# Pair reductions, a spaced scratch tile and a later layer-norm step in the cross stage of a decoder layer

## What was changed

The minimum is stored negated, so that the range, the scaled base and the bias each become a reduction over pairs of rows of `stat` (sum, product, sum). The reductions and the two-operand clamps between them go through `spaced`, a tile in which two of every three numbers are used. A row of `stat` holds the rounding constant from the start. The layer norm's last operation moves from behind its statistics to the end of VectorE's turn, after the second peaks and `normalise`.

```diff
--- before.py
+++ after.py
@@ -219,29 +219,37 @@
 
 
 MAX, MIN, SCALE, INV, BASE, LOW, HIGH, TMP = range(8)
-BIAS = LOW
+BIAS, NEG_MIN, SHIFT = LOW, MIN, HIGH
+
+
+def row_pair(a, m, o):
+
+    return a[:, m:o + 1:o - m, :].rearrange("p m (a b) -> p a b m", b=2)
 
 
 def group_range(dve, st, a, groups):
 
     dve.tensor_reduce(a[:, MAX, :], groups, AX.X, ALU.max)
-    st.did(dve.tensor_reduce(a[:, MIN, :], groups, AX.X, ALU.min))
-
-
-def group_bias(dve, st, a):
+    st.did(dve.tensor_reduce(a[:, NEG_MIN, :], groups, AX.X, ALU.min, negate=True))
+
+
+def group_bias(dve, st, a, spaced):
 
     def step(ins):
         st.did(ins)
         st.wait()
 
+    def in_pairs(m):
+        return a[:, m, :].rearrange("p (a b) -> p a b", b=2)
+
+    apart = spaced[:, :, 0:2]
     st.wait()
-    step(dve.tensor_tensor(a[:, TMP, :], a[:, MAX, :], a[:, MIN, :], ALU.subtract))
-    step(dve.tensor_scalar(a[:, SCALE, :], a[:, TMP, :], 1e-5, 1.0 / LEVELS, ALU.max, ALU.mult))
+    step(dve.tensor_reduce(apart, row_pair(a, MAX, NEG_MIN), AX.X, ALU.add))
+    step(dve.tensor_scalar(in_pairs(SCALE), apart, 1e-5, 1.0 / LEVELS, ALU.max, ALU.mult))
     step(dve.reciprocal(a[:, INV, :], a[:, SCALE, :]))
-    step(dve.scalar_tensor_tensor(out=a[:, TMP, :], in0=a[:, MIN, :], scalar=-1.0, in1=a[:, INV, :],
-                                  op0=ALU.mult, op1=ALU.mult))
-    step(dve.tensor_scalar(a[:, BASE, :], a[:, TMP, :], 0.0, LEVELS, ALU.max, ALU.min))
-    return dve.tensor_scalar(a[:, BIAS, :], a[:, BASE, :], MAGIC, None, ALU.add)
+    step(dve.tensor_reduce(apart, row_pair(a, NEG_MIN, INV), AX.X, ALU.mult))
+    step(dve.tensor_scalar(in_pairs(BASE), apart, 0.0, LEVELS, ALU.max, ALU.min))
+    return dve.tensor_reduce(in_pairs(BIAS), row_pair(a, BASE, SHIFT), AX.X, ALU.add)
 
 
 def group_steps(dve, st, a, groups):
@@ -756,6 +764,7 @@
     rows_in = k.rows_in
     with ExitStack() as own:
         level = [k.buffer(own, f"whole_level{j}", [TILES, P]) for j in range(2)]
+        spaced = k.buffer(own, "whole_spaced", [TILES // 2, 3])
         whole = [k.buffer(own, f"whole{j}", [TILES, P], BF16) for j in range(2)]
         whole_t = [k.buffer(own, f"whole_t{j}", [TILES, P], BF16) for j in range(2)]
         stat = [k.buffer(own, f"whole_stat{j}", [8, TILES]) for j in range(2)]
@@ -1160,12 +1169,14 @@
             dve.tensor_tensor(heads[j][:, :, :], all_heads[:, :, 0:XK], wide(total[:, :], XK), ALU.mult).then_inc(
                 heads_ready, 1)
 
-        def join(j, n, i):
+        def join_stats(j, n):
             dve.wait_ge(joined_ready, n + 1)
             dve.wait_ge(bias_added, n + 1)
             dve.tensor_tensor(joined[j][:, :], banks[:, V, 0:D], x_bias[j][:, :], ALU.add).then_inc(joined_read, 1)
             dve.wait_ge(joined_read, n + 2)
             norm_stats(k, dve, st, ln[j][:, 0:6], ln[j][:, 6:8], ln[j][:, 8:9], joined[j][:, :]).then_inc(cross_var, 1)
+
+        def join_norm(j, n, i):
             dve.wait_ge(cross_scale, n + 1)
             dve.wait_ge(k.cross_stored[j], 16 * i + 16)
             dve.tensor_scalar(crossed[j][:, :], joined[j][:, :], ln[j][:, 6:7], ln[j][:, 9:10],
@@ -1181,7 +1192,7 @@
             dve.wait_ge(steps_stored[j], 16 * i + 16)
             if not (isinstance(n, int) and n < 2):
                 dve.wait_ge(whole_ready, n - 1)
-            group_bias(dve, st, stat[j]).then_inc(scale_ready, 1)
+            group_bias(dve, st, stat[j], spaced).then_inc(scale_ready, 1)
 
         def clip(j, n):
             dve.wait_ge(rounded, n + 1)
@@ -1194,7 +1205,7 @@
             if more:
                 steps_of(1 - j, n + 1, i + 1 if prev else 0)
             if prev:
-                join(1 - j, n - 1, i)
+                join_stats(1 - j, n - 1)
             if more:
                 take_values(1 - j, n + 1)
             if more == 2:
@@ -1202,6 +1213,8 @@
             if more:
                 peaks(0, n + 1)
             normalise(j, n)
+            if prev:
+                join_norm(1 - j, n - 1, i)
 
         dve.wait_ge(k.begun, k.begins["cross"])
         dve.wait_ge(k.cross_loads, 16 * LOADS)
@@ -1209,6 +1222,7 @@
         dve.sem_inc(heads_ready, 1)
         for j in range(2):
             dve.memset(v_ones[j][:, :, XK:XK + 1], 1.0)
+            st.did(dve.memset(stat[j][:, SHIFT, :], MAGIC))
         range_of(0, 0, 0)
         steps_of(0, 0, 0)
         take_values(0, 0)
@@ -1216,7 +1230,8 @@
         peaks(0, 0)
         st.done(1, st.at)
         in_steps(step, dve, st, 2 * (5 + 6))
-        join(1, B - 1, TURNS - 1)
+        join_stats(1, B - 1)
+        join_norm(1, B - 1, TURNS - 1)
         st.done(1, st.at)
 
     return sync, tensor, vector, scalar, gpsimd
```

## The computation

```python
def _layernorm(x, axis=-1, eps=1e-05):
    m = jnp.mean(x, axis=axis, keepdims=True)
    v = jnp.var(x, axis=axis, keepdims=True)
    return (x - m) / jnp.sqrt(v + eps)

def qgroup(w):                      # GS = 128, QMAX = 15
    w2 = w.reshape(-1, GS)
    wmax = jnp.max(w2, -1, keepdims=True)
    wmin = jnp.min(w2, -1, keepdims=True)
    scales = jnp.clip(wmax - wmin, 1e-05, None) / QMAX
    base = jnp.clip(jnp.round(-wmin / scales), 0.0, QMAX)
    wq = (jnp.clip(jnp.round(w2 / scales) + base, 0.0, QMAX) - base) * scales
    return wq.reshape(w.shape)
...
x = _layernorm(x + _L0_attn_ref(x, ...), axis=-1)
x = _layernorm(x + _L0_xattn_ref(x, ctx_1024, ctx_1024, ...), axis=-1)   # 16 heads of 16
x = _layernorm(x + _L0_ffn_ref(x, ...), axis=-1)
```

## Where the time went without the edit

| what | before |
|---|---|
| median of 3 runs | 1294.68 us (1290.55 to 1294.69) |
| profiled execution | 1292.86 us, span 1291.1 us |
| busy: PE, DVE, ACT, POOL | 78%, 78%, 57%, 47% of the span |
| L1047, ScalarE's rounding | 224 of 485 ns |
| L2229, last operation of the finish stage's norm, VectorE, 128 x 256 | 404 ns |
| windows 345.2 to 581.9 us: busy PE, DVE | 212.8, 207.1 us of 236.7 |
| L1119, GpSimd's shift and cast | 32 of 1686 ns, each 128 x 896 |

### Its profile

One profiled execution on the slowest core, in us unless ns is written; L12 is line 12 of the kernel. 1 busy time (PEld: TensorE's weight loads), 2 busy tenths in 40 slices (PEclk: granted clock), 3 DMA queues, 4 the chain that ended last, 5 costly groups with the idle time before them and its releaser, 6 DMA issues.

```text
span 1291.1 us, 25737 instructions
## 1 busy us (share of the span) xinstructions
PE 1005.1 (78%) x7366; PEld 756.9 (59%) x7367; DVE 1004.6 (78%) x2283; ACT 738.8 (57%) x1866; POOL 608.9 (47%) x805
## 2 busy tenths in 40 slices
PE   0334886772588898896799999983799999999980
PEld 0233332341477776774467767653688888888870
DVE  6894899999789888983788888856577777767755
ACT  4785644341488888882465555540566666666650
POOL 3896787776244444441255555543232332332225
PEclk9666978985789888986899999996899999999995
DMA  4953200002233333322123222230111111111105
GB/s 182 399 199 117 92 1 22 11 32 76 84 112 110 110 110 110 110 75 65 33 69 103 85 85 85 82 112 7 36 36 37 41 35 37 41 36 35 41 28 195
DMA packets 51884, 105.70 MB, mean 82 GB/s; under 512 B 9808, under 2 KB 36432, under 8 KB 51328
## 3 DMA queue, kind: packets, MB, share of 16 engines
q1 hardware_dynamic: 47472, 92.39, 20.8%
q0 software_dynamic: 4368, 12.78, 3.2%
HBM read 73.06 MB, written 32.10 MB: 81 GB/s over the span
## 4 chain that ended last, share of the span: by engine, by line
PE 48%; DVE 21%; issue 10%; POOL 6%; ACT 4%; DMA 1%; DVEq 0%; POOLq 0%; SPq 0%; ACTq 0%
PE banks L1996 14%; PE banks L2006 10%; PE banks L1360 4%; PE banks L1403 4%; DVE mix_sums L671 4%; PE banks L1382 2%; PE banks L1395 2%; POOL whole L1119 2%; PE banks L1352 2%; DVE carry L661 2%; ACT whole_level L1047 2%; DVE carry L658 2%; DVE whole_stat L227 2%; DVE peak L1150 1%; DVE top L642 1%
## 5 line engine op out<-in xcount | busy, mean ns | idle before, releaser
L2079 DVE SCALAR_TENSOR_TENSOR expert_gate<-banks,expert_steps,expert_chunk 128x128 f32<-128x128 f32 x546 | 166.1, 346 | 97.1 <-ACT expert_chunk L2041 92.7
L1996 PE MATMUL banks<-expert_parts,levels 128*128 128x128 bf16 x3276 | 228.8, 220 | 8.5 <-issue 5.6
L1996 PEld LDWEIGHTS banks<-expert_parts,levels 128*128 x3276 | 202.7, 98 | 49.2 <-issue 21.5
L2006 PE MATMUL banks<-down,up 128*128 x546 | 176.1, 406 | 0.0
L2041 ACT COPY expert_chunk<-banks 128x256 f32<-128x256 f32 x273 | 101.7, 372 | 102.4 <-PE banks L1996 87.9
L2134 POOL DMA_INDIRECT chosen_d<-expert_y,expert_target x39 | 39.1, 1001 | 203.5 <-ACT expert_y L2051 203.5
L519 PE MATMUL banks<-x_turned,w_rkv 128*128 128x512 f32 (+1 forms) x192 | 98.1, 670 | 38.8 <-DVE weight L652 38.3
L2045 ACT ACTIVATE silu<-expert_gate,expert_steps 128x128 f32<-128x128 f32 x273 | 110.7, 405 | 16.9 <-DVE expert_gate L2079 16.7
L414 PE MATMUL banks<-consts,level 128*128 128x128 f32 x154 | 35.6, 423 | 87.8 <-POOL level L397 87.8
L1119 POOL TENSOR_TENSOR whole<-whole_level,whole_stat 128x896 bf16<-128x896 f32 x32 | 53.3, 1686 | 102.4 <-DVE whole_level L1188 102.4
L2086 DVE SCALAR_TENSOR_TENSOR up<-expert_gate,expert_steps,silu 128x128 f32<-128x128 f32 x273 | 94.0, 344 | 9.3 <-ACT silu L2045 9.3
(11 more groups left out here) (237 smaller groups left out, 2512.7 us busy)
## 6 DMA issues: line engine op xcount, KB each, us to landing
whole_raw<-in_weight_jobs SPq DMA_DIRECT2D x16, 896.0 KB, 5.3
raw<-in_weight_jobs SPq DMA_DIRECT2D x11, 896.0 KB, 5.4
numbers_d<-turned SPq DMA_DIRECT2D x11, 896.0 KB, 5.0
levels_d<-whole_t SPq DMA_DIRECT2D x16, 448.0 KB, 2.7
levels<-levels_d SPq DMA_DIRECT2D x16, 448.0 KB, 3.8
down<-numbers_d SPq DMA_DIRECT2D x16, 448.0 KB, 4.4
finish_moe<-chosen_d SPq DMA_DIRECT2D x8, 512.0 KB, 7.5
normed_d<-normed_parts SPq DMA_DIRECT2D x16, 192.0 KB, 1.9
```

Source lines behind the costliest of these rows:

```text
L1996: last = pe.matmul(banks[:, at, (m * DC + c) * ROWS:(m * DC + c + 1) * ROWS], levels[:, bass.ds(expert * (2 * JOB) + (m * JOB + (f * DC + ...
L2006: last = pe.matmul(banks[:, Y + j, 0:D], up[j][:, f, :], down[:, bass.ds(expert * JOB + f * D, D)], start=(f == 0), stop=(f == FC - 1))
L2079: last = dve.scalar_tensor_tensor(out=gate[slot(j, f)][:, m, :], in0=halves(at)[:, m, 1, :], scalar=steps[j][:, m, 1, f:f + 1], in1=chunk[ ...
```

## Measured

The edit saved 1.1% of the run time.

The kernel took 1276.25 us (median of 4 runs, 1272.83 to 1282.1) against 1293.34 us before in the same comparison: a ratio of 0.9885, 95% interval 0.9855 to 0.9915, 17.1 us less. The profiled execution has a span of 1273.5 us, 17.6 us less than before.

What follows compares the result with a forecast made beforehand. The prediction took VectorE to pace the cross stage, with its gain limited by TensorE at the scores: of about 1.6 us freed, 1.05 us a turn over 15 turns, 16 us, nothing elsewhere, giving 1279 us, between 1270 and 1288.

Steps and rivals of the forecast that it cites:

- Main cause: Cross stage, paced by VectorE: two of its pieces are waits for GpSimd; VectorE can give up about 1.6 us a turn.
- pair sums and spaced operands: VectorE's small operations in the cross stage: in these forms they should run beside GpSimd, freeing 0.62 us a turn.
- The cap: Cross stage: VectorE's 1.14 us of slack at the scores, then waiting for TensorE, lets 1.05 us a turn through, 15 turns.
- The sum of two parts: VectorE's cross-stage turn: 0.62 us from small operations plus 0.7 and 0.3 from LN's last operation, together about 1.6 us.
- Nothing in the other stages: Outside the cross stage: no gain counted; the whole 16 us comes from the cross stage's turns.
- The rival at about 1292 us: Cross stage: pair reductions stand behind GpSimd, later LN store delays ranges, cancelling LN's saving; within 0.5% 0.12, slower 0.03.

## Review

### Why the prediction was right, and where it missed

The prediction said 1279 us, between 1270 and 1288, and the kernel took 1276.25 us.

**Main cause: right.** In the cross stage two VectorE operations stood (took far longer than their own work) while GpSimd's elementwise work ran, one of them with a wait for GpSimd in front of it, and VectorE paced the turn. The change took 0.62 us (796 to 174 ns) from the first small operation, 0.32 us (720 to 405 ns) and 0.66 us of waiting (11.3 to 0.7 us in 16 turns) from the layer norm's (LN's) last operation: 1.6 us a turn, as the prediction summed it. The 15 turns of the stage became 13.9 us shorter, 15.78 to 14.85 us each on average.

**That the small subtraction's time was GpSimd's: shown.** With the same subtraction and half of GpSimd's weight work moved behind the layer norm's power, the subtraction took 163 ns at the median instead of 781, and the LN's operation, which then met the moved half, 1641 ns instead of 720. In the turns shown, the standing operations ended 0.02 to 0.16 us behind GpSimd's. The Trainium skill, page "SBUF — State Buffer", section "Who interferes with whom", states that a VectorE instruction with two SBUF inputs contends with a GpSimd instruction that reads SBUF, that reductions never do on trn2, and that the one that comes second blocks until the other's instruction is done. The traces agree: an operation on two tensors stands (981 ns) even with a spaced output, and the pair reduction takes 173 ns with its result in a contiguous row too.

**What the forms are worth.** The prediction treated "pair sums and spaced operands" as one thing. They answer to different operations: the reduction takes the place of the two-tensor subtraction, and the spaced tile frees the clamp behind it, which otherwise inherits the stand (794 ns against 168). The same section of the Trainium skill says that `tensor_scalar` can enter a mode in which it uses the ports shared with GpSimd, when its operands meet that mode's conditions. The traces agree so far as the contiguous clamp stood and the spaced one didn't. But with a contiguous scratch row the kernel took 1276.76 us and a turn 14.87 us: the tile removed a stand that no longer lay on the path, or by hardly more than 0.1 us.

**The cap: right in its size, by luck, and wrong in its place and in the number of turns.** The prediction let 1.05 of the 1.6 us a turn through, put the rest at the scores, where VectorE had 1.14 us of slack, and counted 15 turns. The thirteen turns between the first and the last became 1.06 us shorter each, 15.85 to 14.79 us. The first and the last turn gained nothing (15.73 and 14.80 us before, 15.79 and 14.73 after): the first has no earlier row to normalise, and what its subtraction gave up (0.56 to 0.17 us) went into its wait for the values (TensorE's value rows for the next batch row), 1.88 us before and 2.31 after; in the last VectorE waits for the scores, 2.65 us before and 3.73 after. So the stage gave 13.9 us and not 16.

The step that failed is reading slack at one meeting point only. The lost part stands at the values: 16.8 us of waiting for TensorE's value matmuls instead of 2.5, while the wait for the scores even fell, from 7.3 to 5.5 us. The values come earlier in the turn than the scores, and the trace before shows their slack too: in the turn that the prediction reads, the value matmuls end at 447.50 and VectorE takes the values at 448.60, 1.10 us later. Ahead of this point the change frees 2.45 us in that turn: 0.97 of the subtraction, 0.67 of waiting, and the LN's operation of 0.81, which moves behind it. The chain to the values runs from VectorE's first peaks over ScalarE's exponential and copy to two groups of matmuls, past everything that the change removes. As the prediction's 1.05 was not worked out from this chain, it is luck that it came so near. Nor are the values the only cap: when VectorE took them behind the ranges (the maxima and minima of a later weight job), the turn stayed (14.89 us), and the wait went half to the scores and half to the next job's load.

**The sum of two parts: not noticed.** The prediction added the parts before the cap and never asked what one alone would do. The pair sums alone gave 1278.84 us (15.01 us a turn) and the later LN alone 1277.29 us (15.03), against 1276.25 us for both. The ratio of each to the kernel before lies within the others' intervals, so the times don't tell them apart; by the turns, either part gives some 80% of what both give (0.77 and 0.75 of 0.93 us). What one part leaves standing fits into the wait that the other opens.

**"Nothing in the other stages": nearly.** From the last clip to the stage's last LN operation the profile shows 3.9 us less, with VectorE and ScalarE as busy as before and TensorE at a mean granted clock of 0.88 instead of 0.64. This difference is the clock's, not the change's by anything shown: in the 15 us behind the last clip the granted clock was 0.69 before and 0.91 after, and 0.74, 0.84, 0.74 and 0.91 in four kernels that have the change in part or in another order. It is over a fifth of the span's difference, and the 13.9 us of the turns alone would have given about 1279 us, within the range too.

**The rival at about 1292 us.** It needed the ranges to wait for the next weight load, as the later LN store goes ahead of it in the queue, and the pair reductions to stand. The wait didn't come in the changed kernel: the ranges waited for no transfer. It came, 7.4 us in 12 turns, when the ranges were drawn ahead of the values. The pair reductions didn't stand either (174 ns).

What stays open: why the clock fell later in the tail; whether the spaced tile pays in an order of work where the values aren't waited for; and whether the pair sum runs beside GpSimd because it is a reduction or because its one input is two rows apart, as no run has a two-tensor operation on scattered rows.

### What to carry to other kernels

When an operation of 14 numbers a partition takes over four times as long as its neighbour (796 against 175 ns here), lay its end beside the ends of GpSimd's instructions: it may be standing for them. Here a reduction over a pair of rows did the work of a two-tensor operation without standing, and an operation that waited for a GpSimd result was better placed where that result was old. Before adding up what two such repairs free, look at every point in the turn where the freed engine meets another one; the first of them to bind caps the sum, and then one repair may do nearly as much as both. And count only the turns that have the work: here the first and the last of fifteen gained nothing.

### What the runs showed of the hardware that was not expected

A stand behind GpSimd is booked as busy time of the standing instruction, not as idle time before it: the small subtraction's 12.7 us count as VectorE's busy time, with 0.1 us of idle. The spaced tile, in which two of three numbers are used, cost nothing at this size: 168 ns for the clamp against 175 for the contiguous one in the kernel before. And how long the subtraction stood depended on when it came: it met the second of GpSimd's two weight operations of 1.68 us and stood to its end, 1.13 to 1.14 us in turns at the upper clock, and 0.54 us in a turn in which VectorE had waited for TensorE and came later.
